# A two-layer transformer on one core: the second attention's mixing moved into its last slots, and the experts' weights brought by DMA

## What was changed

The mixing's memory products, the transposes of the first four token tiles and those of the routing weights become turns of the three rotating banks in slots 66 to 79, with their VectorE and ScalarE parts in the same slots. The products with Wo are accumulated in banks 4 to 7 together with the down products, so that X is added to once, at the end. The order of TensorE's work is set by pairs of slots, with the value products between the scores. The matmul L1618 is gone: the routing weights are stored to DRAM once and read back by DMA, broadcast over the rows of each chunk, into a ring of three buffers; VectorE multiplies by them from SBUF. The VectorE and DMA loops over the chunks are unrolled. The diff, cut to its core:

```diff
+        MIX_TURNS = {66: [("memory", 0), ("memory", 1)], 68: [("memory", 2), ("memory", 3)], 70: [("mixed", 0)],
+                     72: [("mixed", 1)], 74: [("memory", 4), ("memory", 5)], 76: [("routed", 0), ("routed", 1)],
+                     78: [("memory", 6), ("memory", 7)]}
+
         def turns():
 
             order = []
-            for n in range(SLOTS):
+            for n in range(0, SLOTS, 2):
                 if n < TILES:
-                    order += [("score", 2 * n), ("score", 2 * n + 1)]
-                if max_quad(n) is not None:
-                    order.append(("max", max_quad(n)))
+                    order += [("score", y) for y in range(2 * n, 2 * n + 4)]
+                if max_quad(n + 1) is not None:
+                    order.append(("max", max_quad(n + 1)))
                 if z_quad(n, Z_TURN) is not None:
                     order.append(("z", z_quad(n, Z_TURN)))
+                order += MIX_TURNS.get(n, [])
             return order
...
+        def turn_used(pe, k):
+
             old, j = TURNS[k]
             if old == "score":
                 pe.wait_ge(s_max1, j + 1)
             elif old == "max":
                 pe.wait_ge(s_max_rows, j + 1)
+            elif old == "z":
+                pe.wait_ge(s_att, j + 1)
+            elif old == "memory":
+                pe.wait_ge(s_mix_a, j + 1)
+            elif old == "mixed":
+                pe.wait_ge(s_mixT_sb, j + 1)
             else:
-                pe.wait_ge(s_att, j + 1)
+                pe.wait_ge(s_wT1, j + 1)
+
+        def turn_free(pe, kind, i):
+
+            k = TURNS.index((kind, i)) - TURN_BANKS
+            if k >= 0:
+                turn_used(pe, k)
+
+        def turns_over(pe, b):
+
+            turn_used(pe, max(k for k in range(len(TURNS)) if k % TURN_BANKS == b))
...
-            for n in range(SLOTS):
-                if n == LAG_T:
+            for n in range(0, SLOTS, 2):
+                t = n - LAG_T
+                if n == LAG_T - 1:
                     pe.wait_ge(s_mem, STEPS)
                     pe.wait_ge(s_k_rows, 4)
                     pe.wait_ge(s_lg, 1)
-                if LAG_T <= n < TILES + LAG_T:
-                    turned(n - LAG_T)
+                if 0 <= t < TILES:
+                    turned(t)
                 if n < TILES:
-                    score(n)
-                if max_quad(n) is not None:
-                    turn_max(max_quad(n))
+                    score(2 * n)
+                    score(2 * n + 1)
+                if product_tiles(n) is not None:
+                    value_products(product_tiles(n))
+                if n < TILES:
+                    score(2 * n + 2)
+                if 0 <= t + 1 < TILES:
+                    turned(t + 1)
+                if n < TILES:
+                    score(2 * n + 3)
+                if max_quad(n + 1) is not None:
+                    turn_max(max_quad(n + 1))
+                if n == SLOTS - 2:
+                    gate_step(0, 0, 0, first=True)
                 if z_quad(n, Z_TURN) is not None:
                     turn_z(z_quad(n, Z_TURN))
-                if product_tiles(n) is not None:
-                    value_products(product_tiles(n))
+                for kind, i in MIX_TURNS.get(n, []):
+                    if kind == "memory":
+                        mix_memory(pe, i)
+                    elif kind == "mixed":
+                        mix_turn(pe, i)
+                    else:
+                        mix1_turn_weights(pe, i)
...
+                if n in (72, 74):
+                    mix_turned_out(act, (n - 72) // 2)
...
+                    if q % 2:
+                        mix_attended_factors(dve, q // 2)
                     if q == QUADS - 2:
                         mix1_route(dve)
+                if n in (67, 69):
+                    mix_memories(dve, n - 67)
+                    mix_add(dve, n - 67)
+                    mix_add(dve, n - 66)
+                if n in (75, 79):
+                    mix_memories(dve, 4 + (n - 75) // 2)
+                if n == 77:
+                    mix1_weights_out(dve)
...
-            if r >= 2:
-                pe.wait_ge(s_att_added, r - 1)
-            for t in (2 * r, 2 * r + 1):
+            for t in range(2):
+                at = (2 * r + t) % QT * P
                 for c in range(KC):
-                    mm = nc.tensor.matmul(bank[6 + r % 2][:, (t % 2) * D:(t % 2 + 1) * D],
-                                          L1c["mixed"][:, c, t * P:(t + 1) * P], L1a["w_out"][:, c, :],
-                                          start=(c == 0), stop=(c == KC - 1))
-            mm.then_inc(s_wo1, 1)
+                    nc.tensor.matmul(bank[4 + r][:, t * D:(t + 1) * D], mixed[r // 2][:, c, at:at + P],
+                                     L1a["w_out"][:, c, :], start=False, stop=False, skip_group_check=True)
...
+        def mix_memories(dve, first):
+
+            for t in (first, first + 1):
+                mem = turn_bank("memory", t)[:, 0:HEADS1 * C].rearrange("p (m h c) -> p m h c", m=KC, h=HM)
+                inv = mix_inv[:, t % 2, :]
                 dve.wait_ge(s_memout, t + 1)
-                nc.vector.reciprocal(inv.rearrange("p (m h) -> p m h", m=KC), mem[:, :, :, DH1]).then_inc(s_inv1, 1)
-                mix_steps[0] += 1
-                if t != tiles[0]:
-                    mix_add(dve, t - 1)
-                dve.wait_ge(s_inv1, mix_steps[0])
+                mix_step(dve, nc.vector.reciprocal(inv.rearrange("p (m h) -> p m h", m=KC), mem[:, :, :, DH1]))
                 mix_step(dve, nc.vector.tensor_tensor(inv, inv, L1d["gates"][:, 0, :], ALU.mult))
                 if t >= 4:
                     dve.wait_ge(s_mixT, t // 2 - 1)
-                out = L1c["out"][:, t % 4, :].rearrange("p (m h d) -> p m h d", m=KC, h=HM)
+                out = mix_out[:, t % 4, :].rearrange("p (m h d) -> p m h d", m=KC, h=HM)
                 nc.vector.tensor_tensor(out, mem[:, :, :, 0:DH1], inv.rearrange("p (m h o) -> p m h o", m=KC, o=1)
                                         .broadcast_to((P, KC, HM, DH1)), ALU.mult).then_inc(s_mix_a, 1)
...
-        def mix_added(dve, r):
-            dve.wait_ge(s_wo1, r + 1)
-            rows = X[:, 2 * r:2 * r + 2, :]
-            nc.vector.tensor_tensor(rows, bank[6 + r % 2][:, :].rearrange("p (t d) -> p t d", t=2), rows,
-                                    ALU.add).then_inc(s_att_added, 1)
...
+        def weight_parts(c):
+
+            first, last = P * c // F1, (P * c + P - 1) // F1
+            return [(e, max(0, F1 * e - P * c), min(P, F1 * (e + 1) - P * c)) for e in range(first, last + 1)]
+
+        def weights_loaded(c):
+
+            return 16 * sum(len(weight_parts(k)) for k in range(c % 3, c + 1, 3))
...
+        def weights_load(sp, c):
+
+            if c >= 3:
+                sp.wait_ge(s_hid1, 2 * (c - 2))
+            for e, low, high in weight_parts(c):
+                sp.dma_start(weights1[low:high, c % 3, :],
+                             routed1[e:e + 1, :].broadcast_to((high - low, TOKENS))).then_inc(s_weights1[c % 3], 16)
+
         def mix1_loads(sp):
-            with sp.Fori(1, FC) as c:
+            for k in range(3):
+                chunk_load(sp, k, 1)
+            sp.wait_ge(s_wT1, 2)
+            sp.dma_start(routed1, L1d["wT"][0:E1, :]).then_inc(s_routed1, 16)
+            sp.wait_ge(s_routed1, 16)
+            for c in range(3):
+                weights_load(sp, c)
+            for c in range(2, FC):
                 for k in range(3):
                     chunk_load(sp, k, c)
+                if c + 1 < FC:
+                    weights_load(sp, c + 1)
...
-        def weights(n, x, c, first=False):
-            nc.tensor.wait_ge(s_pick2, c + 1)
-            if not (first and x == 0):
-                nc.tensor.wait_ge(s_hid1, n)
-            nc.tensor.matmul(bank[2][:, :], M1["pick"][0:2 * E1, :], M1["wT"][0:2 * E1, x * SEQ:(x + 1) * SEQ],
-                             start=True, stop=True).then_inc(s_ex1, 1)
-
-        def mix1_turn_weights(pe):
-            pe.wait_ge(s_split1, 2)
-            pe.wait_ge(s_mix_a, NT)
-            for t in range(NT):
-                mm = nc.tensor.transpose(bank[2 if t < 4 else 3][0:2 * E1, (t % 4) * P:(t % 4 + 1) * P],
-                                         f(M1["w_split"][:, t, :]), ident[:, :])
-                if t % 4 == 3:
-                    mm.then_inc(s_wT1_ps, 1)
+        def mix1_turn_weights(pe, x):
+            pe.wait_ge(s_split1, 1)
+            turn_free(pe, "routed", x)
+            for t in range(QT):
+                mm = nc.tensor.transpose(turn_bank("routed", x)[0:E1, t * P:(t + 1) * P], L1d["w"][:, QT * x + t, :],
+                                         ident[:, :])
+            mm.then_inc(s_wT1_ps, 1)
...
-            pe.wait_ge(s_att_added, 4)
+            up_step(0, 0, 0, first=True)
             for r in range(4):
```

(161 more changed lines are left out.)

33 lines of the change are left out of this document (5 added, 28 removed).

## What the kernel has to compute

```python
# attention: 16 heads of 16; q, k after rotary embedding
k_feat = elu(k) + 1;  q_feat = elu(q) + 1
memory = einsum('bhsd,bhse->bhde', k_feat, v)
mem_out = einsum('bhsd,bhde->bhse', q_feat, memory) / einsum('bhsd,bhd->bhs', q_feat, k_feat.sum(2))[..., None]
attn = softmax(q @ k.T * scale) @ v
combined = g * mem_out + (1 - g) * attn          # g = sigmoid(gate) of each head
attention = combined @ Wo.T
# experts: 8 of width 176, the two best of each token, weights tw from a softmax over the two
h = silu(x @ gate_proj[e].T) * (x @ up_proj[e].T)
experts = sum over e of tw[:, e] * (h @ down_proj[e].T)
x = x + attention + experts
```

## Baseline

| Quantity | Value |
|---|---|
| median of 3 runs | 764.81 us (763.0 to 766.83) |
| profiled execution | 763.58 us, span 761.7 us |
| busy over the span | PE 92%, DVE 62%, ACT 49%, POOL 42% |
| 540 to 560 us, attention slots | PE 18.18, DVE 15.88, ACT 13.52 of 20 us |
| 610 to 620 us, last slots | PE 8.34, DVE 2.58, ACT 8.46 of 10 us |
| 630 to 640 us, mixing | PE 7.51, DVE 6.62 of 10 us at a granted clock of 0.66 |
| 660 to 700 us, expert chunks | PE 40.00, DVE 12.91, POOL 26.58 of 40 us |
| four transposes of 128x128 (L1295) | 0.66 us |
| zero fills ahead of the experts (L1645, three in the records) | 0.81 us |

### Profiler output for the unedited kernel

How to read it: one execution, slowest core, us unless ns; L and a number is a source line. 1 busy time by engine, 2 the same in 40 slices (tenths; PEclk the granted TensorE clock), 3 DMA queues, 4 the chain that set the end, 5 groups by cost and what they waited for, 6 DMA issues and landing times.

```text
span 761.7 us, 12818 instructions
## 1 busy us (share of the span) xinstructions
PE 700.8 (92%) x3809; PEld 539.1 (71%) x3812; DVE 473.1 (62%) x1163; ACT 371.1 (49%) x770; POOL 320.9 (42%) x399
## 2 busy tenths in 40 slices
PE   3989999999999999999999996799989978999996
PEld 2678888889888888989776665765333327677775
DVE  6567566675767577674657857976878836333333
ACT  2566465564656466562546652803666671122221
POOL 4656572466426483343224471802000001466663
PEclk9999999999999999999999998965999998999999
DMA  6101010011003000000055610351342000011111
GB/s 218 43 14 38 19 56 1 1 43 58 14 1 100 6 1 0 0 0 1 4 198 190 204 63 0 56 96 41 57 71 44 1 21 1 20 41 40 40 41 61
DMA packets 22421, 36.28 MB, mean 48 GB/s; under 512 B 5697, under 2 KB 12609, under 8 KB 22369
## 3 DMA queue, kind: packets, MB, share of 16 engines
q1 hardware_dynamic: 22368, 35.70, 17.0%
HBM read 28.21 MB, written 1.11 MB: 38 GB/s over the span
## 4 chain that ended last, share of the span: by engine, by line
PE 59%; issue 13%; DVE 11%; POOL 8%; ACT 5%; DMA 1%; SPq 1%; POOLq 0%; DVEq 0%; ACTq 0%
PE bank L332 8%; PE bank L1591 7%; PE bank L1639 5%; PE bank L684 4%; PE bank L1287 3%; PE bank L1267 3%; DVE farena L1365 3%; PE bank L294 2%; DVE bank L406 2%; PE bank L263 2%; PE bank L1255 2%; PE bank L676 2%; ACT rarena L384 2%; PE bank L677 2%; POOL farena L499 2%
## 5 line engine op out<-in xcount | busy, mean ns | idle before, releaser
L499 POOL TENSOR_TENSOR farena<-farena,small 128x128 f32<-128x128 f32 (+3 forms) x128 | 91.4, 720 | 171.2 <-DVE small L427 168.8
L361 ACT ACTIVATE farena<-bank,small 128x128 f32<-128x128 f32 (+3 forms) x128 | 67.6, 528 | 108.9 <-DVE small L406 108.1
L1365 DVE TENSOR_REDUCE farena<-bank 128x1 f32<-128x512 f32 x128 | 80.3, 684 | 25.9 <-PE bank L1267 25.8
L332 PE MATMUL bank<-xnT_hi,rarena 128*128 128x512 f32 x256 | 82.9, 406 | 1.5 <-DVE xnT_lo L125 1.4
L1338 ACT ACTIVATE farena<-bank 128x1024 f32<-128x1024 f32 x64 | 62.6, 1021 | 34.4 <-PE bank L1255 34.4
L354 ACT ACTIVATE rarena<-bank 128x512 fp32r<-128x512 f32 (+3 forms) x128 | 55.7, 435 | 39.0 <-PE bank L294 38.7
L413 DVE TENSOR_TENSOR rarena<-bank,rarena 128x512 fp32r<-128x512 f32 (+3 forms) x128 | 62.2, 486 | 5.0 <-ACT rarena L354 4.4
L406 DVE CUSTOM_DVE_ANT_0 bank<-bank,mask 128x128 f32<-128x128 f32 (+3 forms) x128 | 62.9, 491 | 1.3 <-PE bank L310 0.6
L438 DVE SCALAR_TENSOR_TENSOR rarena<-bank,small,rarena 128x512 fp32r<-128x512 f32 x64 | 47.7, 745 | 21.2 <-ACT rarena L384 21.2
L294 PE MATMUL bank<-ident,farena 128*128 128x128 f32 x320 | 56.5, 275 | 0.0
L1747 DVE TENSOR_TENSOR farena<-bank,farena 128x512 f32<-128x512 f32 x22 | 15.2, 691 | 65.4 <-PE bank L1591 65.4
(11 more groups left out here) (211 smaller groups left out, 1824.6 us busy)
## 6 DMA issues: line engine op xcount, KB each, us to landing
rarena<-routed SPq DMA_DIRECT2D x16, 512.0 KB, 3.8
rarena<-rarena SPq DMA_DIRECT2D x96, 64.0 KB, 2.3
farena<-in_m_chunk SPq DMA_DIRECT2D x33, 128.0 KB, 2.0
farena<-in_w_qk SPq DMA_DIRECT2D x16, 256.0 KB, 2.7
farena<-in_m_expert SPq DMA_DIRECT2D x16, 192.0 KB, 2.7
farena<-in_w_v SPq DMA_DIRECT2D x4, 512.0 KB, 3.2
farena<-in_w_o SPq DMA_DIRECT2D x4, 512.0 KB, 3.3
X<-in_x SPq DMA_DIRECT2D x2, 512.0 KB, 4.6
```

What stands on the lines that cost most here:

```text
L332: mm = nc.tensor.matmul(out, lhs, rhs, start=(m == 0), stop=(m == len(terms) - 1))
L361: nc.scalar.activation(prob[:, uu % 4, tri(i):tri(i) + w], score_bank[i % 2][:, 0:w], ACT.Exp, bias=neg_max[:, i:i + 1], scale=-1.0, accum ...
L499: nc.gpsimd.tensor_tensor(p, p, row_inv[:, uu % 2, i:i + 1].broadcast_to((P, (i + 1) * P)), ALU.mult).then_inc(s_prob, 1)
L1365: nc.vector.tensor_reduce(L1b["row_max"][:, q % 2, i, 2 * (n // QT % 2) + j:2 * (n // QT % 2) + j + 1], turn_bank("score", 2 * n + j), X_AXIS,
```

## Timing with the edit

The edit saved 2.6% of the run time.

The median went from 764.84 us to 744.6 us (four runs each, 742.99 to 748.2 after); the ratio is 0.9738, with a 95% interval of 0.9709 to 0.9768. The execution profiled after took 748.2 us, the longest of the four, with a span of 746.4 us; it began the score slots 2.4 us later than the one of before, and its granted clock fell again around 570 us (0.91 from 560 to 580 us, 1.00 before the change), so it shows 15.3 us of the gain.

A forecast was written before the change was run, and what follows sets the result against it. The prediction took TensorE to bound the experts and a relay among VectorE, GpSimd and TensorE the mixing. About 14 us (mixing), 4.5 us (experts) and 2.5 us (attention slots) made 21 us off 764.8 us: 743.5 us, range 735 to 752 us.

The forecast's parts named there:

- what TensorE must do there after the last value products: Mixing: TensorE's remaining work up to the first back product, 17.6 us of a 34.1 us gap, so 16.5 us go.
- the size that was given back: Last slots: 2.5 us taken off the mixing's 16.5 us gain, leaving about 14 us.
- ScalarE's copies and the turns: Last slots: ScalarE, setting the pace, gets two more copies and turns wait for banks; 2.5 us given back.
- The removed matmul: Experts: about 21 spreading matmuls of 0.42 us on the path, 8.8 us, of which 4.5 us were counted as gain.
- the split of the down weights and the remainder: Experts: GpSimd's 1.38 and 1.29 us between back products, some 3 us with handovers, against 2.78 us of projections.
- the meeting: Experts: VectorE's second product reads SBUF alone while GpSimd works there; no size of its own within the 4.5 us.
- spreading the scores: Attention slots: VectorE waits 25.9 us for scores over the loop; spreading them evenly returns some 2.5 us.

## Looking back

### Why the prediction was right

The forecast was 743.5 us in a range of 735 to 752 us; the kernel took 744.6 us against 764.84 us.

**The main cause is that the mixing no longer stands between the attention and the experts.** From the start of the last value products to the first back product (with all products with Wo) it took 35.2 us before and 19.1 us after. The forecast had counted what TensorE must do there after the last value products, 17.6 us, where 18.1 us were measured, and expected 16.5 us to go; 16.1 us went. With the mixing moved back behind the last slots and everything else of the change kept, that stretch took 30.1 us and the kernel 751.06 us. So the overlap alone is 11.0 us of the 16.1 us; less what the last slots pay for it, it is worth 7.8 us by the traces and 6.5 us by the medians. It is the largest single part of the gain, and not the whole of it. The other 5.1 us came together with the new order, the single sum into X, three of GpSimd's four multiplications, of some 1.1 us each, that now come before the last value products, and the clock: over that stretch the granted clock was 0.90 before, where TensorE stood waiting for up to 2.5 us at a time, 0.94 with the mixing moved back, and 1.00 in the change, where it was busy for 18.50 of 19.15 us. No run parts these.

**The last slots got longer, as was feared, and by the size that was given back.** The eight steps from the 24th to the 32nd value products went from 18.1 to 20.9 us; with the mixing moved out of them they took 17.7 us. The forecast gave back 2.5 us, and 2.8 us were measured. It named ScalarE's copies and the turns; the trace shows TensorE without a break there, 20.90 us busy of 20.90 us. So the cost is TensorE's added work more than waiting.

**The removed matmul returned less than half of its time, near the forecast, but mostly for another reason, so this part of the hit is luck.** About 21 matmuls of 0.42 us are 8.8 us; the forecast kept 4.5 us, and the chunks took 99.1 us before and 95.2 us after, 3.9 us less. The forecast held the pace to the split of the down weights and the remainder, about 3 us against 2.78 us of projections. That wait is there, 0.55 us in each chunk, but it is not what took most of the time back: with VectorE's first product kept in PSUM, which took away the lengthening that the next paragraph tells of, the chunks took 91.8 us, 7.3 us less than before, with the same wait. The trace of the change shows a larger loop: down split, remainder, gate split, up split, 5.9 us of GpSimd, and then 3.3 us in which TensorE does a projection and a back product, together 9.22 us a chunk. Two matmuls of the removed shape, put back into each chunk, lengthened it by 0.58 us, and the kernel by 4.9 us and not by the 8.4 us that ten chunks of two would cost if TensorE set the pace.

**What holds the loop up is that VectorE's second product now reads two operands from SBUF while GpSimd works.** That product, 0.69 us alone, took 1.19 us beside the gate and up splits, and the first half of the up split took 1.06 us in place of 0.61 us. With the first product kept in PSUM, both were back at their short times, a chunk took 8.83 us in place of 9.22 us and the kernel 740.1 us. The forecast had named the meeting but put no price of its own on it; it is 0.4 us a chunk, 3.4 us in the chunks of the traces and 4.5 us between the medians, about as much as the removal of the matmul brought. The Trainium skill, page "SBUF — State Buffer", section "Who interferes with whom", states that a VectorE instruction with two SBUF inputs contends with a GpSimd instruction that reads SBUF, and one with at most one SBUF input, outside the two-port modes, does not. The traces agree: beside GpSimd the product took 1.19 us with two inputs from SBUF, and 0.69 us with one from PSUM.

**The attention slots gave about what was forecast, but as the difference of two larger terms, which the forecast did not have.** The forecast took 2.5 us from spreading the scores. VectorE's waits for scores fell from 25.9 to 20.8 us. From the first to the 24th value products it took 77.0 us before and, with the mixing moved back behind the last slots, 70.0 us, both at a granted clock of 0.97. With only the old order within a pair of slots put back it took 75.4 us, against 71.6 us at the same clock of 0.94, and the kernel took 749.3 us, 4.7 us more; what else shortened the slots no run took apart. Against this, the time from the first scores to the first value products grew, from 33.0 us before to 34.8 us after, and to between 35.0 and 35.9 us in the profiles of the four variants. There the router's products now come two tiles together between the scores, and VectorE waits up to 3.2 us at a time for scores. This start was not forecast, and no run took it apart.

The measured terms are 16.1 - 2.8 + 3.9 = 17.2 us. From the first scores to the 24th value products it took 110.0 us before and 105.9 to 106.8 us in the three variants that keep the new order, 3.2 to 4.1 us less (109.3 us in the change's profiled execution, with its lower clock). Together that is 20.4 to 21.3 us, against 20.2 us between the medians. The terms come from different executions, so the sum checks their size and proves no single one.

### What to carry to other kernels

When a relay of small steps between two stages needs engines that are idle in the slots before, move it into those slots and count what the busiest engine still has to do behind them; that count gave the new length within 0.5 us (17.6 us forecast, 18.1 us measured). Subtract what the slots pay: 11.0 us there cost 3.2 us here. When an operation is taken off the engine that seems to set a loop's pace, follow the whole loop of releases through every engine before the time is booked, and ask which operations the change itself lengthens: here GpSimd's seven tasks in a row, one of them longer than before, let 0.34 of 0.84 us a chunk come back, and 0.73 us without the lengthening. And an operand that moves from PSUM to SBUF can cost its time on a neighbour: the product stood beside the loop, but the GpSimd operation that it held up stood in it. Look for one instruction with two mean times.

### What the runs showed of the hardware

VectorE's product of 128x512 with both operands in SBUF and GpSimd's multiplication of 128x256 took longer where they met, 0.69 to 1.19 us and 0.61 to 1.06 us; in that meeting the GpSimd operation that was already running when the product began kept its 0.73 us, and the one that began within the product was the one lengthened. The same product that met no GpSimd instruction, at 687.40 us, kept 0.69 us. A broadcast of 512 KB of routing weights from DRAM over 128 rows landed in 3.8 us, and in the chunks of the change neither VectorE nor the chunk's own loads of 128 KB (2.0 us to landing before, 2.1 us in the chunks after) show a wait for it; with the mixing moved back behind the last slots, VectorE waited 2.0 us once for the first of these transfers. A matmul of 16x128 by 512 put into the loop cost 0.58 us of its period, more than the 0.42 us it had in the chain of the kernel before.
